# One transposing transfer per attention step instead of one per probability tile

**Profiler page.** One profiled execution on the slowest core, in us unless ns is written; L12 is line 12 of the kernel. 1 busy time (PEld: TensorE's weight loads), 2 busy tenths in 40 slices (PEclk: granted clock), 3 DMA queues, 4 the chain that ended last, 5 costly groups with the idle time before them and its releaser, 6 DMA issues. The chain is left out here.

```text
span 2744.4 us, 63811 instructions
## 1 busy us (share of the span) xinstructions
PE 2566.5 (94%) x19106; PEld 1559.5 (57%) x19106; DVE 2354.4 (86%) x6801; ACT 1915.2 (70%) x4325; POOL 2172.9 (79%) x2596
## 2 busy tenths in 40 slices
PE   3789999999999999999999999999999999999965
PEld 2345566656555665655566565566656556665533
DVE  3789999998999999899999989999999999998742
ACT  1477777777777777777777777777777777777642
POOL 1488888888888888888888888888888888888741
PEclk8899999999999999999999999999999999999986
DMA  3487877888787888788778877878887787887741
GB/s 117 85 148 142 142 140 143 152 145 138 142 143 142 140 152 145 138 144 141 142 140 152 146 138 142 142 140 143 152 145 139 138 144 141 144 151 125 117 82 28
DMA packets 1345816, 372.58 MB, mean 136 GB/s; under 512 B 1255200, under 2 KB 1344064, under 8 KB 1345472
## 3 DMA queue, kind: packets, MB, share of 16 engines
q1 hardware_dynamic: 1345472, 368.49, 75.2%
HBM read 56.07 MB, written 14.45 MB: 26 GB/s over the span
## 5 line engine op out<-in xcount | busy, mean ns | idle before, releaser
L1681 POOL TENSOR_TENSOR probs<-en,probs 128x441 f16<-128x441 f32 x896 | 914.4, 1043 | 124.0 <-ACT probs L976 119.5
L965 ACT ACTIVATE sm<-sm,nmx 128x441 f32<-128x441 f32 x896 | 583.9, 655 | 236.0 <-DVE nmx L1289 235.9
L1675 POOL TENSOR_SCALAR en<-sm,rec 128x441 f32<-128x441 f32 x896 | 584.1, 665 | 167.1 <-DVE rec L1296 167.1
L1289 DVE CUSTOM_DVE_ANT_0 sm<-scores,mask 128x441 f32<-128x441 f32 x896 | 515.9, 613 | 79.4 <-PE scores L603 29.2
L976 ACT ACTIVATE probs<-sm,rec 128x441 f16<-128x441 f32 x896 | 545.6, 656 | 53.3 <-DMA probsT<-probs 26.9
L646 PE MATMUL front<-wtok_s,patches 128*128 128x256 f32 x1536 | 367.8, 390 | 11.6 <-DVE bias_rows L1210 9.9
L646 PEld LDWEIGHTS front<-wtok_s,patches 128*128 128x128 f32 x1536 | 283.3, 191 | 86.1 <-issue 38.9
L1379 DVE MATCH_REPLACE8 score<-top,score 128x441 f32<-128x441 f32 x512 | 305.0, 605 | 0.0
L1377 DVE MAX8 top<-score 128x8 f32<-128x441 f32 x512 | 288.9, 607 | 1.2
L636 PE MATMUL rest<-probsT,v_h 128*64 128x441 f16 x2048 | 240.0, 355 | 13.9 <-DVE fx_l L1210 10.9
L571 PE MATMUL front<-zT,wqkv_h 128*128 128x441 f16 x512 | 181.0, 353 | 6.9 <-DVE q_l L1210 3.7
(11 more groups left out here) (238 smaller groups left out, 7095.9 us busy)
## 6 DMA issues: line engine op xcount, KB each, us to landing
patches<-xt SPq DMA_DIRECT2D x96, 384.0 KB, 4.3
probsT<-probs SPq DMA_TRANSPOSE x1024, 3.3
patches<-xt SPq DMA_DIRECT2D x64, 192.0 KB, 3.4
out<-res SPq DMA_DIRECT2D x32, 384.0 KB
swT<-sw_hl SPq DMA_TRANSPOSE x128, 3.2
out<-res SPq DMA_DIRECT2D x32, 57.0 KB
probsT<-wqkv SPq DMA_DIRECT2D x1, 1024.0 KB, 6.2
probsT<-wout SPq DMA_DIRECT2D x2, 512.0 KB, 7.9
```

Of the source, the lines that this page charges most:

```text
L965: A_(sm[n][:, 0:TOKENS], sm[n][:, 0:TOKENS], ACT.Exp, scale=-1.0, bias=nmx[:, n:n + 1], accum_out=den[:, n:n + 1]).then_inc(exp_done, 1)
L1289: V.tensor_tensor_reduce(out=sm[n][:, 0:TOKENS], in0=score_banks[n][:, 0:TOKENS], in1=mask[B.turn()][:, t, 0:TOKENS], scale=-SCALE, scalar ...
L1675: G_.tensor_scalar(en[j][:, 0:TOKENS], sm[n][:, 0:TOKENS], rec[:, n:n + 1], 1.0, ALU.mult, ALU.mult)\
L1681: G_.tensor_tensor(probs[n][:, 1, 0:TOKENS], en[j][:, 0:TOKENS], probs[n][:, 0, 0:TOKENS], ALU.subtract)\
```

**Timings so far.**

- time, median of 3 runs: 2746.0 us (2745.36 to 2748.61)
- profiled execution: time, span: 2746.26 us, 2744.4 us
- mean granted TensorE clock: 0.979 of full speed
- TensorE matmul busy: 2566.5 us (94%)
- VectorE busy: 2354.4 us (86%)
- GpSimd busy: 2172.9 us (79%)
- ScalarE busy: 1915.2 us (70%)
- main DMA queue: 368.49 MB, 75.2% of 16 engines

**Reference program.**

```python
adj = _knn_adjacency(x, 32)                       # x: layer-normed tokens, (32, 441, 256)
q, k, v = split_heads(x @ Wqkv)                   # 8 heads of 64
dots = einsum('bhnd,bhmd->bhnm', q, k) * SCALE
attn = softmax(where(adj[:, None], dots, -inf))   # (32, 8, 441, 441)
out = einsum('bhnm,bhmd->bhnd', attn, v)          # needs attn with m on the partitions
h = h + merge_heads(out) @ Wout + bout
```

**Patch.** The two tiles of a step lie side by side in one buffer, `step_probs`, of which there are two. One transposing transfer per step turns both (two transfers, one per half of the partitions, in the two steps of last rows), after the second tile's low part is written. There are two `turned` semaphores, one for even and one for odd steps, and the three places that use them follow.

```diff
-        probs = [sb(f"probs{b}", [P, 2, WIDE], fp16) for b in range(4)]
+        step_probs = [sb(f"step_probs{b}", [P, 2, 2, WIDE], fp16) for b in range(2)]
+        probs = [step_probs[b // 2][:, b % 2, :, :] for b in range(4)]
...
-        turned = [sem(f"turned{n}") for n in range(4)]
+        turned = [sem(f"turned{n}") for n in range(2)]
...
-                for j in range(2):
-                    slot = 2 * (s % 2) + j
-                    sp.wait_ge(low_done, img.count(TILES, 2 * s + j + 1))
-                    take_wait()
-                    if p is not None:
-                        sp.dma_start(probsT[:, 2 * (p % 2) + j, :, cols_of(t)],
-                                     probs[slot][:, :, :].rearrange("p x n -> p (x n)"),
-                                     transpose=True).then_inc(turned[slot], 16)
-                    else:
-                        for i in range(2):
-                            sp.dma_start(probsT[:, 2 * i + j, :, TAIL0:NP],
-                                         probs[slot][i * HALF:(i + 1) * HALF, :, :].rearrange("p x n -> p (x n)"),
-                                         transpose=True).then_inc(turned[slot], 16)
+                sp.wait_ge(low_done, img.count(TILES, 2 * s + 2))
+                take_wait()
+                if p is not None:
+                    to = 2 * (p % 2)
+                    sp.dma_start(probsT[:, to:to + 2, :, cols_of(t)].rearrange("p j b k -> p (j b) k"),
+                                 step_probs[s % 2][:, :, :, :].rearrange("p j x n -> p (j x n)"),
+                                 transpose=True).then_inc(turned[s % 2], 16)
+                else:
+                    for i in range(2):
+                        sp.dma_start(probsT[:, 2 * i:2 * i + 2, :, TAIL0:NP].rearrange("p j b k -> p (j b) k"),
+                                     step_probs[s % 2][i * HALF:(i + 1) * HALF, :, :, :].rearrange("p j x n -> p (j x n)"),
+                                     transpose=True).then_inc(turned[s % 2], 16)
...
-                    for j in range(2):
-                        pe.wait_ge(turned[2 * odd + j], img.count(LANDED, landed(done[odd])))
+                    pe.wait_ge(turned[odd], img.count(LANDED, landed(done[odd])))
...
-                        act.wait_ge(turned[n], before.count(LANDED, landed(s_)))
+                        act.wait_ge(turned[s % 2], before.count(LANDED, landed(s_)))
```

**Estimate beforehand.** The prediction took TensorE to bound the kernel, with slack absorbing the delay in steady state and the drain adding 1 us: 2746 + 1 = 2747 us. It predicted 2747.5 us, range 2740 to 2764.

**After the run.** The edit cost 1.0% of the run time.

| | before | after |
|---|---|---|
| time, median | 2746.31 us (4 runs, 2745.36 to 2748.61) | 2774.68 us (4 runs, 2771.81 to 2780.76) |
| span of the profiled execution | 2744.4 us | 2770.0 us |
| TensorE busy | 2566.5 us | 2571.2 us |
| mean granted TensorE clock | 0.979 | 0.980 |

The change makes the kernel slower by 28 us: the ratio is 1.0105, with a 95% interval of 1.0084 to 1.0126. Of the 25.6 us between the two spans, TensorE spends 4.7 more busy and 20.9 more idle, at the same clock. The first lines are from the costliest groups of the changed kernel, and answer to the earlier trace rows; the column behind the bar is the idle time just before.

What follows compares the result with a forecast made beforehand.

Steps and rivals of the forecast that it cites:

- TensorE sets the pace, and does not wait for the turned tiles: TensorE is busy 90% or more of nearly every slice; it waited only 0.4 us for turned probabilities in the whole run.
- The larger transfer would land 4.3 us after its issue, against 3.3: Doubled transposing transfer, judged by zT's transpose: the pair's second tile lands about 1.0 us later, its first about 2.0.
- The slack would take the delay in steady state: ScalarE (busy 70%) and GpSimd (79%) wait longer, but VectorE and the score banks stand before TensorE; no steady loss expected.
- The drain would cost about 1 us: At the end of the run, where nothing overlaps, the last step's transfer lands about 1 us later.
- The strongest way to a slower time: ScalarE's 45 traced waits each grow about 1 us, TensorE loses about 45: about 2791 us; slower by over 0.2%: 0.27.
- Fewer transfers: 512 of 1,024 transfers go; TensorE's saved semaphore waits are worth no more than the few microseconds it idles there.

**Why the prediction was wrong.**

**The main cause.** The change makes ScalarE wait longer before it may refill a probability buffer, and ScalarE's stream is ordered: behind that wait stand copies for the slice attention of another image, for which TensorE waits. With the change these waits of ScalarE for transfers rose from 28.9 us (50 waits) to 121.7 us (126 waits), and the time from 2746.3 to 2774.7 us. With a third step buffer, which takes that wait away and leaves the merged transfer as it is, the kernel took 2744.4 us, within the interval the time of the kernel before.

**TensorE sets the pace, and does not wait for the turned tiles.** That was right and stayed so: its wait for them rose from 0.4 to 3.6 us.

**The larger transfer would land 4.3 us after its issue, against 3.3.** It was 4.5. From the two figures the prediction had the second tile land about 1 us later and the first about 2. The first was right (2.0 us in the median); the second was 0.7, since the kernel before issues the second tile's transfer only behind the first's, a median of 0.54 us after its subtraction. It can be worse: a transfer issued 3.2 us after zT's transpose took 7.1 us to land, the longest of the run.

**The slack would take the delay in steady state: it had to pass VectorE and the score banks, where TensorE hardly waited.** This is the step that failed. The score banks indeed never held TensorE (1.6 us before, 0.3 after). But the delay has a second way out that the prediction did not follow: whatever ScalarE does next. The refill of step 0 of an image stands just ahead of the copies of tokenT and tokenQ, and that of step 1 just behind them and ahead of the next copies of the same work. They feed a serial chain of small products in the slice attention of the image before, to which TensorE's own order leaves little slack. With the matmuls of the two traces matched one to one, 0.74 of the 0.81 us lost per turn of the pipeline (one image) stand in that chain (0.24 ahead of the tokenQ product, 0.40 ahead of the transposes of the attention weights, 0.10 behind them). When ScalarE waited for both tiles' transfers before the first refill, with nothing else changed, in steps 0 and 1 alone, the time was 2756.9 us; the same joint wait in the twelve other steps gave 2749.1 us, though there ScalarE's waits grew more (by 28.0 against 17.2 us). The busy shares of 70 and 79% that were to show slack are means over the whole run, and say nothing of the point where the wait stands. The Trainium skill, "PSUM — Partial Sum Buffer", section "Engine vs sequencer instructions", says that the queues of ScalarE, VectorE and GpSimd are strictly first in, first out; the trace agrees, with a copy in the changed kernel whose input was ready at 1872.33 us and which ScalarE began at 1874.38, behind a refill that had waited 2.96 us.

**The drain would cost about 1 us, and that is the sum.** SyncE's first output store starts at 272.8 us before and 278.8 after, its last at 2740.5 and 2766.0. So 6.0 us are lost up to the first store and 19.5 between the first store and the last, nearly all of it image by image. The term for the steady state, put at zero, was the one mis-sized: over 26 turns it measured 21.2 us. The drain's own 1 us cannot be read off: in the last 100 us the lag of the changed kernel's matmuls fell from 28.4 to 25.5 us, but there the granted clock differs between the two traces (0.89 before and 1.00 after, in the 30 us that begin 104 us before the end).

**The strongest way to a slower time** was told as 45 waits of ScalarE, each longer by 1 us, all passed to TensorE: 2791 us. It named the right wait and was given too little weight. The number of waits was wrong, since refills that had not waited began to, and not all of the waiting was passed on: 92.8 us more of it gave 28 us of time. In these runs the part passed on went by what stands behind the wait in ScalarE's order.

**The separate cost of merging.** Fewer transfers brought nothing that could be measured here, and cost nothing that shows in the times: with three buffers, one transfer per step took 2744.4 us and one per tile 2745.2. With two buffers and separate transfers, both released only when the second tile was done and waited for together, the kernel took 2786.8 us; so merging is even the better way to send tiles that are released late. What costs is that the first tile's buffer is held until the second tile has landed: waiting for both tiles' transfers alone, with transfers as before, took 2763.3 us.

**What to carry to other kernels.**

Merging two transfers also merges their release and their completion: the first part leaves later, and its buffer comes free with the last part. Before doing it, look at who waits for that buffer and at everything that stands behind the wait in that engine's order, other work of other stages included; here a wait on an engine with idle time cost what the work behind it in that engine's order was short of, not what the wait lasted. If the merge is wanted, give the merged unit one buffer more; with it the loss was gone here (2744.4 against 2774.7 us), though the room for it was made by leaving out the low halves of two weights.

**What the runs showed of the hardware.**

Doubling the columns of an SBUF to SBUF transpose, 128x1024 to 128x2048 in fp16, raised the time from issue to landing. The lines are those of the full-row transfers alone, before and after; the median of 3.3 us for all of the smaller transfers includes the shorter ones of the last rows.

```profile
DMA to landing us min/median/max: 3.0/3.4/6.3
```

```profile
DMA to landing us min/median/max: 4.2/4.5/7.1
```

If the rest grows with the size, the part that does not is, as an estimate, 2 x 3.4 - 4.5 = 2.3 us by the medians and 2 x 3.0 - 4.2 = 1.8 us by the shortest. The Trainium skill, "DMA: Bandwidth & Descriptors", section "Anatomy of one DMA — SWDGE (gpsimd) path", gives a fixed part of about 2.0 us; it does so for transfers issued by GpSimd, and these, issued by SyncE, come out close to it. Transposes that follow the larger one in the queue landed later: z2T's took 4.9 us in place of 4.5, and with three buffers 4.9 with the merged transfers and 4.6 with the separate ones.
